# Six image tiles instead of eight embedded ahead of the first projection, in a vision tower on one core

## The chip, the cores and the metric

The kernel runs on one core of one Trainium2 chip, as one launch. The metric is device time in microseconds (us). Three runs of the kernel before took 195.34 us (median), from 195.03 to 196.91.

## The reference

64 images of 3x96x96 are cut into 36 patches of 16x16 each. What is computed, cut to its core (all in float32):

```
h  = concat(cls, patches @ proj_w.T + proj_b) + pos          # 64 x 37 x 192
u  = layernorm(h)
z  = causal_conv3(u @ W_lin.T + b_lin)                       # 576 channels, 3 taps per channel
xs = z[0:192], z[192:384];  v = z[384:576] + u
for i in 0, 1:                                               # filters h_i: window, L1-normalised over channels
    v = v + softmax_channels(xs[i]) * (long_conv(h_i, v) + v * B_i)
h  = h + v + v @ W_out.T + b_out
n  = layernorm(h); logits = n @ weights_in.T                 # 21 nodes
h  = h + sum over a walk of depth 11 of gelu(logit) * weights_out
```

## The kernel before

**Tiles and steps.** The 2304 patch rows are 19 tiles of 126 rows (a leading row holds the class token). `STEPS` are groups of four tiles, g = 0 to 4, the last with three. Each step goes through five chunks of 128 output channels of the first projection, c = 0 to 4. All engines run the same double loop over (g, c), each with its part in program order, and meet through semaphores. No engine changes its order at run time.

**What happens to a tile.** TensorE *embeds* it (line 1007: 6 matmuls that the trace counts as 12), VectorE adds the position (line 728 into `h`) and takes its moments (lines 742 and 744). GpSimd makes the reciprocal deviation for a whole step (`rsqrt`, lines 546 and 549), VectorE *normalises* the tile into `u` (line 754), TensorE *turns* two tiles at a time (lines 1020 and 1024), and ScalarE copies the turned pair into `uTA` and `uTB` (`u_evac`, lines 601 and 602). When both pairs of a step are there, `in_project(g, c)` (line 1041) makes a chunk of 128 channels for the whole step. ScalarE applies the last tap of the short convolution out of PSUM (`last_tap`, line 617), VectorE the other two (`first_taps`, lines 768 and 773). One step later, the gates of a tile are turned back (line 1055), VectorE takes their maxima (line 778), ScalarE the exponentials (line 636), GpSimd scales them (line 565); the v rows are turned (lines 1064 and 1066) and added to `u` by VectorE (lines 784 and 728). Finished pairs go through DRAM and come back in another layout in `VG`.

**Who does what at (g, c).** On TensorE, in this order: `in_project(g, c)`, the turn of a pair of step g+1 (`turned_in`: at c = 2 and 3), the gates and v rows of step g-1 (`BACK`: tile 0 at c = 1, tile 1 at c = 2, tiles 2 and 3 at c = 3), and an embedding of step g+2 (at c = 0 to 3). Tiles 0 to 7 are embedded ahead of the loop. On VectorE: the taps, the normalisations of step g+1 (two tiles at c = 1, two at c = 2), sums, maxima, v rows, and last the position and moments of the tile embedded. On ScalarE: the last tap, `u_evac`, the filter blocks, the exponentials. From projection 15 on (chunk (3, 0)) `in_project` waits until all 19 tiles have been added up (`h_ready`, `TILES`), because it takes over the bank of the embeddings; from tile 8 on each embedding uses that single bank and waits for VectorE to have added the tile before it.

**Filter blocks.** The filters are written to DRAM and read back as strips (lines 487, 364 and 366; SP's queue). ScalarE spreads them into nine Toeplitz blocks (`blocks`, line 629), placed by hand: `BLOCKS_AT` puts block 0 at (0, 3) and block 1 at (0, 4), behind `u_evac` of the same chunk. Block 0 waits on ScalarE until its strip has landed.

**Afterwards.** A short weight product (lines 1109 and 1110), warm-up matmuls (line 991), the long convolution as 256 matmuls (line 1132), output projection, tree walk and stores.

Of the kernel before, what the change touches and what calls it, by code (L numbers as in the profile page):

```python
# [35 lines left out]
TILES = -(-IMAGES * PATCHES // HALF_ROWS)  # L36
# [37 lines left out]
def build(nc, xT, wproj, posb, wlinA, wlinB, convw, woutA, woutB, woutT, filt, fpar, lags, ident, wffi, wffo, out):  # L74
    ctx = ExitStack()
    with ctx:
# [204 lines left out]


        BACK = {1: [0], 2: [1], 3: [2, 3]}
        BLOCKS_AT = {(0, 3): [0], (0, 4): [1], (1, 0): [2], (1, 1): [3], (1, 4): [4, 5], (2, 0): [6], (2, 1): [7], (2, 4): [8]}
        LAST = len(STEPS) - 1
        V_AT = {(LAST, 0): STEPS[-2][:2], (LAST, 1): STEPS[-2][2:], (LAST, 2): STEPS[-1]}
# [4 lines left out]
        def at(g, k):  # L291
            return STEPS[g][k:k + 1] if 0 <= g < len(STEPS) and k >= 0 else []

        def pairs_of(g):
            return list(range(STEPS[g][0] // 2, STEPS[g][-1] // 2 + 1))
# [20 lines left out]

        def turned_in(g, c):

            return pairs_of(g)[c - 2:c - 1] if g < len(STEPS) and c >= 2 else []

        PAIRS = [ts[k:k + 2] for ts in STEPS for k in range(0, len(ts), 2)]

# [211 lines left out]
        def _(pool):  # L534
# [8 lines left out]
            def rsqrt(g, mv_sem, ve_sem, out_sem):  # L543
                ts = STEPS[g]
                pool.wait_ge(mv_sem, ts[-1] + 1)
                nc.gpsimd.tensor_scalar(vareps[:, 0:len(ts)], mv[:, ts[0]:ts[-1] + 1, 1], EPS, None,
                                        ALU.add).then_inc(ve_sem, 1)
                pool.wait_ge(ve_sem, g + 1)
                nc.gpsimd.tensor_tensor(rstd[:, ts[0]:ts[-1] + 1], vareps[:, 0:len(ts)], neghalf[:, 0:len(ts)],
                                        ALU.pow).then_inc(out_sem, 1)  # L550
# [17 lines left out]
            for g in range(len(STEPS)):  # L568
                if STEPS[g][0] < DVE_SCALES:
                    for t in STEPS[g]:  # L570

                        if g + 3 < len(STEPS) and t == STEPS[g][len(STEPS[g + 3]) - 1]:
                            rsqrt(g + 3, mv_ready, ve_ready, rstd_ready)
                        softmax_scale(t)
            pool.wait_ge(gate_ready, DVE_SCALES)
            to_memory(pool, gate_rows, SPLIT, BATCH, D, g_written[0])
            pool.wait_ge(g_written[0], 16)
# [15 lines left out]
        def _(act):  # L593
# [56 lines left out]
            for g in range(len(STEPS) + 1):  # L650
                for c in range(len(ZCH)):
                    if g < len(STEPS):
                        last_tap(g, c)
                    for p in turned_in(g + 1, c):
                        u_evac(p)
                    for n in BLOCKS_AT.get((g, c), []):
                        blocks(n)


                    for t in back(g - 1, c - 1 if len(STEPS) - 2 <= g < len(STEPS) else c):  # L660
                        exponentials(t)
                    for t in at(g + 3, c - 1):
                        if t >= AHEAD + 2 * BATCH:
                            load(t)

            def vT_evac(k):

# [58 lines left out]
        def _(dve):  # L726
# [100 lines left out]
            for t in STEPS[0][2:]:  # L827
                embed(t)
            normalise(STEPS[0], rstd_ready, u_ready)
            for t in STEPS[1]:  # L830
                embed(t)

            dve.wait_ge(w_summed, 1)
# [4 lines left out]
            for g in range(len(STEPS) + 1):  # L838
                for c in range(len(ZCH)):
                    if g < len(STEPS):  # L840
                        first_taps(g, c)
                    for t in at(g + 1, 2 * c - 2) + at(g + 1, 2 * c - 1) if c else []:
                        if t >= USLOTS:

                            dve.wait_ge(vtok_ready, t - USLOTS + 1)
                        normalise([t], rstd_ready, u_ready)
                    for t in back(g - 1, c - 1):
                        inverse_sums(t)
                        if t >= DVE_SCALES:

                            dve.wait_ge(rsum_ready, t + 1)
                            for i in range(ORDERS):
                                e = gates(t)[:, :, i, :]
                                ins = nc.vector.tensor_scalar(e, e, rsum[:, t, i:i + 1], None, ALU.mult)
                            ins.then_inc(gate_last, 1)
                    for t in back(g - 1, c):
                        maxima(t)
                    for t in v_at(g, c):
                        v_tokens(t)
                    for t in at(g + 2, c):  # L860
                        embed(t)


# [121 lines left out]
        def _(pe):  # L985
# [90 lines left out]
                ins = mm(bank[3][0:128, 0:ORDERS * SEQ].rearrange("p (i l) -> p i l", i=ORDERS), ones_sb[:, :],  # L1076
                         fabs[:, c, :, 0:SEQ], start=(c == 0), stop=(c == 1))
            ins.then_inc(norm_all, 1)
            for t in STEPS[0][2:] + STEPS[1]:
                embed(t)  # L1080
            pe.wait_ge(w_rest, 16 * 5)
            pe.wait_ge(ones_ready, 2)
# [6 lines left out]
            for g in range(len(STEPS) + 1):  # L1089
                for c in range(len(ZCH)):  # L1090
                    for n in ahead(g, c):
                        in_project(*divmod(n, len(ZCH)))
                    for p in turned_in(g + 1, c):
                        turn(p, u_ready, uT_ready, uT_copied)
                    for t in back(g - 1, c):
                        turn_gates(t)
                    for t in v_at(g, c):
                        turn_v(t)
                    for t in at(g + 2, c):
                        embed(t)  # L1100


# [174 lines left out]
```

## Time and profile before

| what | value |
|---|---|
| profiled execution, its own time | 195.4 us |
| its span | 193.5 us |
| median of the runs | 195.34 us |
| mean granted TensorE clock | 0.957 of full |
| TensorE matmul busy | 172.1 us (89%) |
| VectorE busy | 126.7 us (65%) |
| ScalarE busy | 79.6 us (41%) |
| GpSimd busy | 49.6 us (26%) |
| DMA read and written | 19.39 MB and 7.31 MB |

The span is what the hardware profiler saw between the first and the last instruction; the execution's own time is 1.9 us longer. Shares of the whole span mix stages with different limits, so a change in the projection stage has to be read from that stage: from about 27 us, where the first projection starts, to about 120 us, where the long convolution starts. Idle time ahead of an instruction stands in square brackets in the timelines, with what ended it.

### The profile page before, as it was taken

To read this page: it belongs to the slowest core of one execution; us is meant where nothing else is said; L and a number is where in the kernel's file an instruction comes from. 1 tells how busy PE (TensorE), PEld (TensorE's weight loads), DVE (VectorE), ACT (ScalarE), POOL (GpSimd) and SP (SyncE) were. 2 spreads that over 40 slices of the span, in tenths; PEclk is the share of its full clock that TensorE was granted. 3 is DMA by queue.
4 is the path that set the end of the run, shared out by engine and by line. 5 is a ranking of instruction groups with operands and counts; after the bars stand their busy time and mean duration, and the time that the engine had idled before them with its cause. 6 is when DMAs were issued, how large, how long until landed. Compare 5 with 4: busy or idle time off the path is not lost.

```text
span 193.5 us, 2907 instructions
## 1 busy us (share of the span) xinstructions
PE 172.1 (89%) x930; PEld 137.1 (71%) x930; DVE 126.7 (65%) x380; ACT 79.6 (41%) x221; POOL 49.6 (26%) x76
## 2 busy tenths in 40 slices
PE   7799969999999999989786589999999979969890
PEld 2599847776778577535565464999999667859780
DVE  4274625874788688869999658049986525667840
ACT  2100023239945984593845540000000189997320
POOL 7502020002004270464663744000000003435200
PEclk9999999999999999999998557999999999999996
DMA  6999588987750608257669898920000000000076
GB/s 203 336 390 403 210 179 171 170 187 202 192 189 2 199 14 210 55 135 192 154 182 252 225 236 238 176 60 0 0 3 0 0 2 0 3 0 0 0 177 214
DMA packets 18564, 26.88 MB, mean 139 GB/s; under 512 B 4564, under 2 KB 13252, under 8 KB 18217
## 3 DMA queue, kind: packets, MB, share of 16 engines
q1 hardware_dynamic: 17750, 24.59, 46.8%
q0 software_dynamic: 656, 1.73, 3.6%
q10 hardware_dynamic: 144, 0.39, 0.8%
q8 instruction: 7, 0.11, 0.3%
q14 instruction: 7, 0.06, 0.1%
HBM read 19.39 MB, written 7.31 MB: 138 GB/s over the span
## 4 chain that ended last, share of the span: by engine, by line
PE 47%; DMA 18%; ACT 13%; DVE 13%; issue 4%; SPq 2%; DVEq 0%; ACTq 0%
PE bank L1132 16%; DMA toep_sb<-filter_rows 9%; PE bank L1007 8%; PE bank L1041 7%; ACT zc L678 5%; DMA filter_rows<-filt_sb 5%; PE bank L991 4%; DMA xbuf<-in_xT 3%; DVE zc L768 3%; ACT toep_sb L629 3%; PE bank L1055 3%; PE bank L1188 3%; DVE zc L773 2%; ACT zc L617 2%; DVE nmax L778 2%
## 5 line engine op out<-in xcount | busy, mean ns | idle before, releaser
L1132 PEld LDWEIGHTS bank<-VG,toep_sb 111*111 111x111 f32 x256 | 31.0, 178 | 1.5 <-issue 0.6
L1132 PE MATMUL bank<-VG,toep_sb 111*111 111x128 f32 (+1 forms) x256 | 32.0, 289 | 0.0
L678 ACT COPY zc<-bank 64x144 f32<-64x144 f32 (+1 forms) x54 | 14.2, 262 | 39.8 <-PE bank L1150 38.5
L565 POOL TENSOR_SCALAR stage<-stage,rsum 127x192 f32<-127x192 f32 x24 | 18.1, 766 | 35.3 <-DVE rsum L790 35.3
L1041 PE MATMUL bank<-uTA,wlinA_sb 128*128 128x504 f32 (+5 forms) x50 | 23.8, 557 | 1.2 <-ACT uTB L602 0.7
L617 ACT ACTIVATE zc<-bank,convw_sb 128x504 f32<-128x504 f32 (+5 forms) x25 | 18.1, 733 | 15.9 <-PE bank L1041 15.9
L1041 PE MATMUL bank<-uTB,wlinB_sb 128*128 128x504 f32 (+5 forms) x50 | 23.9, 559 | 0.0
L768 DVE SCALAR_TENSOR_TENSOR zc<-bank,convw_sb,zc 128x490 f32<-128x490 f32 (+3 forms) x25 | 16.9, 676 | 7.5 <-ACT zc L617 7.5
L1007 PE MATMUL bank<-wproj_sb,VG 128*127 128x192 f32 x120 | 21.0, 327 | 0.6 <-DVE h L728 0.6
L1007 PE MATMUL bank<-wproj_sb,xbuf 128*127 128x192 f32 x108 | 20.0, 336 | 1.5 <-DMA wproj_sb<-in_wproj 0.7
L1007 PEld LDWEIGHTS bank<-wproj_sb,VG 128*127 128x127 f32 x120 | 19.6, 189 | 2.4 <-issue 2.4
L1007 PEld LDWEIGHTS bank<-wproj_sb,xbuf 128*127 128x127 f32 x108 | 18.1, 195 | 3.7 <-issue 1.6
L728 DVE TENSOR_TENSOR zc<-bank,VG 111x512 f32<-111x512 f32 x16 | 11.0, 687 | 10.8 <-DMA VG<-gate_rows 7.7
L636 ACT ACTIVATE stage<-bank,nmax 127x192 f32<-127x192 f32 x28 | 11.5, 418 | 14.2 <-DVE nmax L778 14.2
L728 DVE TENSOR_TENSOR h<-bank,h 127x384 f32<-127x384 f32 (+1 forms) x16 | 8.3, 530 | 13.1 <-PE bank L1163 10.4
L773 DVE SCALAR_TENSOR_TENSOR zc<-bank,convw_sb,zc 128x476 f32<-128x476 f32 (+3 forms) x25 | 16.6, 662 | 0.0
L1041 PEld LDWEIGHTS bank<-uTB,wlinB_sb 128*128 128x128 f32 (+1 forms) x50 | 9.2, 184 | 10.2 <-issue 9.6
L586 POOL TENSOR_SCALAR vareps<-mv 127x2 f32<-127x2 f32 (+1 forms) x10 | 2.5, 251 | 50.2 <-ACT u L698 41.0
L1162 PE MATMUL bank<-woutA_sb,zc 128*127 128x214 f32 x38 | 10.7, 363 | 4.0 <-ACT zc L678 3.9
L1055 PE MATMUL bank<-ident_sb,zc 128*127 128x128 f32 x57 | 10.8, 319 | 3.8 <-ACT stage L636 2.1
L1055 PEld LDWEIGHTS bank<-ident_sb,zc 128*127 128x127 f32 x57 | 9.6, 226 | 6.4 <-issue 4.0
L601 ACT COPY uTA<-bank 128x253 f32<-128x253 f32 (+2 forms) x10 | 3.6, 357 | 19.2 <-PE bank L1024 19.2
(111 smaller groups left out, 278.5 us busy)
## 6 DMA issues: line engine op xcount, KB each, us to landing
VG<-in_xT SPq DMA_DIRECT2D x10, 381.0 KB, 8.6
token_rows<-stage SPq DMA_DIRECT2D x6, 567.0 KB
VG<-token_rows SPq DMA_DIRECT2D x18, 189.0 KB
xbuf<-in_xT SPq DMA_DIRECT2D x8, 381.0 KB, 16.4
toep_sb<-filter_rows SPq DMA_DIRECT2D x3, 660.8 KB
out_rows<-h SPq DMA_DIRECT2D x9, 189.0 KB
toep_sb<-filter_rows SPq DMA_DIRECT2D x3, 327.8 KB
strip_sb<-filter_rows SPq DMA_DIRECT2D x3, 327.8 KB
```

Source lines behind the costliest of these rows:

```text
L565: ins = nc.gpsimd.tensor_scalar(s, s, rsum[:, t, i:i + 1], None, ALU.mult)
L617: nc.scalar.activation(zc[0:m, g % 2, ch, cols], z_bank(n)[0:m, cols], ACT.Identity, bias=convw_sb[0:m, ch, 3:4], scale=convw_sb[0:m, ch, ...
L636: nc.scalar.activation(gates(t)[:, :, i, :], xs_bank(t)[0:ROWS, i * D:(i + 1) * D].rearrange("p (g d) -> p g d", g=GROUPS), ACT.Exp, bias= ...
L678: nc.scalar.copy(to, src[:, g, :, 1:]).then_inc(vT_copied, 1)
L728: return nc.vector.tensor_tensor(o, a, b, op)
L768: nc.vector.scalar_tensor_tensor(dst[:, :, 1:], src[:, :, 0:PATCHES - 1], convw_sb[0:m, ch, 1:2], dst[:, :, 1:], ALU.mult, ALU.add).then_i ...
L773: nc.vector.scalar_tensor_tensor(dst[:, :, 2:], src[:, :, 0:PATCHES - 2], convw_sb[0:m, ch, 0:1], dst[:, :, 2:], ALU.mult, ALU.add).then_i ...
L1007: ins = mm(tok_bank(t)[0:ROWS, 0:D], images(t)[:, c * ROWS:(c + 1) * ROWS], wproj_sb[:, c, :], start=(c == 0), stop=(c == KCH - 1))
L1041: ins = mm(z_bank(n)[0:m, cols], w[0:rows, c0:c0 + m], src[0:rows, g % 2, cols], start=a, stop=not a)
L1055: ins = nc.tensor.transpose(xs_bank(t)[0:ROWS, c * 128:(c + 1) * 128], zc[:, g % 2, c, rows_of(t)], ident_sb[:, :])
L1132: ins = mm(y_block(n)[:, :, j:j + wide], toep[i][:, d, :], V3[:, :, d:d + wide], start=True, stop=True)
L1162: mm(dst, vTA[s % 2][:, cols], woutA_sb[:, :], start=True, stop=False)
```

## The change

Tiles 6 and 7 are no longer embedded ahead of the loop, on TensorE and on VectorE. The loop's embeddings follow a table, `EMBED_AT`: tiles 6 and 7 at (0, 0) and (0, 1), 8 and 9 at (0, 3) and (0, 4); 10, 11, 12, 13 at the same four chunks of step 1; 14, 15, 16, 17 at those of step 2, with tile 18 behind tile 17 at (2, 4). The chunk c = 2 embeds nothing. The pairs of steps 1 to 3 are normalised at c = 2 and 3 (were: 1 and 2) and turned and copied at c = 3 and 4 (were: 2 and 3). For the last step, g+1 = 4, both stay where they were. GpSimd makes the reciprocal deviations of step g+3 behind all four scalings of step g (was: ahead of the last of them, or of the third tile for step 4). ScalarE's load of tile 18 moves from (1, 3) to (2, 1). The filter blocks, the projections and everything behind chunk (2, 4) keep their places.

```diff
+        EMBED_AT = {(g, c): [t] for g in range(3) for c, t in zip((0, 1, 3, 4), range(BATCH * (g + 2) - 2, BATCH * (g + 2) + 2))}
+        EMBED_AT[2, 4].append(TILES - 1)
...
         def turned_in(g, c):
-            return pairs_of(g)[c - 2:c - 1] if g < len(STEPS) and c >= 2 else []
+            first = 2 if g == LAST else 3
+            return pairs_of(g)[c - first:c - first + 1] if g < len(STEPS) and c >= first else []
+
+        def normalised_at(g, c):
+
+            k = 2 * (c - (1 if g + 1 == LAST else 2))
+            return at(g + 1, k) + at(g + 1, k + 1)
...
                     for t in STEPS[g]:
-                        if g + 3 < len(STEPS) and t == STEPS[g][len(STEPS[g + 3]) - 1]:
-                            rsqrt(g + 3, mv_ready, ve_ready, rstd_ready)
                         softmax_scale(t)
+                    if g + 3 < len(STEPS):
+                        rsqrt(g + 3, mv_ready, ve_ready, rstd_ready)
...
-                    for t in at(g + 3, c - 1):
-                        if t >= AHEAD + 2 * BATCH:
-                            load(t)
+                    if (g, c) == (2, 1):
+                        load(TILES - 1)
...
-            for t in STEPS[1]:
+            for t in STEPS[1][:2]:
                 embed(t)
...
-                    for t in at(g + 1, 2 * c - 2) + at(g + 1, 2 * c - 1) if c else []:
+                    for t in normalised_at(g, c):
...
-                    for t in at(g + 2, c):
+                    for t in EMBED_AT.get((g, c), []):
                         embed(t)
...
-            for t in STEPS[0][2:] + STEPS[1]:
+            for t in STEPS[0][2:] + STEPS[1][:2]:
                 embed(t)
...
-                    for t in at(g + 2, c):
+                    for t in EMBED_AT.get((g, c), []):
                         embed(t)
```

## Rows read from the trace of the kernel before

**Rows 1.** Stretches: us, then PE, PEld, DVE, ACT, POOL busy, PEclk, DMA, GB/s

```profile
20.00:27.40 7.40, 5.59 (x36) 5.12 (x36) 3.35 (x16) 1.26 (x4) 1.28 (x2) 1.00 0.68 187
27.40:44.60 17.20, 17.19 (x76) 12.36 (x77) 10.87 (x32) 5.71 (x9) 0.30 (x2) 1.00 0.89 174
44.60:64.40 19.80, 19.57 (x97) 14.53 (x96) 15.42 (x46) 14.24 (x29) 4.00 (x5) 1.00 0.49 137
64.40:82.00 17.60, 17.55 (x85) 12.56 (x84) 13.71 (x41) 11.44 (x22) 6.11 (x9) 1.00 0.48 127
82.00:104.60 22.60, 18.83 (x84) 11.54 (x82) 20.76 (x68) 15.03 (x47) 12.33 (x18) 1.00 0.69 176
```

**Rows 2.** The chain of waits, 24 to 86 us: start, length, what

```profile
24.78 18.21 DMA toep_sb<-filter_rows
43.01 2.33 ACT toep_sb L629
45.99 2.22 ACT toep_sb L629
...
55.72 1.99 PE bank L1007 x12
```

**Rows 3.** Timeline of ScalarE, chunks (0, 3) and (0, 4)

```profile
41.69 0.37 ACT L602 COPY uTB<-bank 64x252 f32<-64x252 f32 x1
43.01 2.33 ACT L629 ACTIVATE toep_sb<-toep_sb,lags_sb 111x2368 f32<-111x2368 f32 x1 [0.95 <-DMA toep_sb<-filter_rows]
45.24 0.76 ACT L617 ACTIVATE zc<-bank,convw_sb 85x505 f32<-85x505 f32 x1
```

**Rows 4.** Timeline of TensorE, the start of the loop

```profile
20.20 4.14 PE L1007 MATMUL bank<-wproj_sb,VG 128*127 128x192 f32 x24 [0.37 <-DVE h L728]
24.18 0.52 PE L1084 MATMUL bank<-wffi_sb,ones_sb 128*128 128x21 f32 x4
...
27.41 1.11 PE L1041 MATMUL bank<-uTA,wlinA_sb 128*128 128x505 f32 x2 [0.72 <-ACT uTB L602]
```

**Rows 5.** Timeline of TensorE, projections (1, 0) and (3, 0)

```profile
44.65 1.01 PE L1041 MATMUL bank<-uTA,wlinA_sb 128*128 128x504 f32 x2
...
82.03 1.01 PE L1041 MATMUL bank<-uTA,wlinA_sb 128*128 128x504 f32 x2
```

**Rows 6.** Timeline of VectorE, taps, addition, normalisation, maxima; taps of (3, 0)

```profile
48.90 0.73 DVE L768 SCALAR_TENSOR_TENSOR zc<-bank,convw_sb,zc 128x490 f32<-128x490 f32 x1 [1.25 <-ACT zc L617]
...
50.39 0.35 DVE L728 TENSOR_TENSOR h<-bank,pos_sb 127x192 f32<-127x192 f32 x1
...
53.28 0.66 DVE L754 TENSOR_SCALAR u<-h,mv,rstd 127x192 f32<-127x192 f32 x2
53.86 0.55 DVE L778 TENSOR_REDUCE nmax<-bank 127x2 f32<-127x384 f32 x1
...
86.23 0.73 DVE L768 SCALAR_TENSOR_TENSOR zc<-bank,convw_sb,zc 128x490 f32<-128x490 f32 x1 [0.16 <-ACT zc L617]
```

**Rows 7.** Timeline of GpSimd, the second instruction of `rsqrt`

```profile
44.53 1.04 POOL L549 TENSOR_TENSOR rstd<-vareps,neghalf 127x4 f32<-127x4 f32 x1
```

**Rows 8.** DMA issues: the load of tile 18, KB, us from issue to landing

```profile
xbuf<-in_xT ACTq DMA_DIRECT2D x1, 381.0 KB, 3.2
```

**Rows 9.** Stretches of TensorE alone: us, busy, granted clock, DMA, GB/s

```profile
104.00:105.00 1.00, 0.70 (x4) 1.00 0.87 278
105.00:106.00 1.00, 1.00 (x4) 0.55 0.88 270
...
118.00:120.00 2.00, 2.00 (x5) 0.81 0.81 246
```

**Rows 10.** Timeline of TensorE at both clocks

```profile
104.30 0.35 PE L1064 MATMUL bank<-ident_sb,zc 128*127 128x128 f32 x1 [1.50 <-DVE stage L728]
...
114.28 5.91 PE L991 MATMUL bank<-wproj_sb 128*128 128x512 f32 x8
...
151.88 1.90 PE L991 MATMUL bank<-wproj_sb 128*128 128x512 f32 x4
```

## The prediction, made before the changed kernel was run

> **What bounds the kernel now.** I read the engines' busy time by stretch first, then the chain of waits, then the timelines of the single engines.
>
> The stretches show a change of limit [rows 1]. From 27.4 us, where the first projection starts, to 82.0 us, where projection (3, 0) starts, TensorE is busy 54.3 of 54.6 us. VectorE is busy 40.0 us there. From 82.0 to 104.6 us it is the other way: VectorE 20.8 of 22.6 us, TensorE 18.8. So up to (3, 0) every microsecond that TensorE gets more, or idles, moves the end; behind it VectorE's chain carries the shift.
>
> The chain of waits adds a fact that the sums hide: it enters this stage through a DMA. The filter strips land at 42.99 us, ScalarE starts block 0 at 43.01, and only later does the chain go over to TensorE and its embeddings [rows 2]. ScalarE stood 0.95 us before that block [rows 3]. Everything queued behind block 0 on ScalarE is pinned to the strips' landing, whatever TensorE does.
>
> **Part 1, ahead of the loop.** Without tiles 6 and 7, line 1084 and the two turns follow tile 5 directly. Tile 6 began at 20.20 after an idle 0.37, so tile 5 ended at 19.83, and line 1084 began at 24.18 [rows 4]: 24.18 - 19.83 = 4.35 us. Their other inputs are there: the four normalised tiles of step 0 were older than tile 4's addition. The first projection moves from 27.41 to 23.06. VectorE's 2 x 1 us for these tiles moves into the loop, where it has room [rows 1].
>
> **Part 2, chunks (0, 3) and (0, 4): what the lead meets.** The strips do not depend on any embedding: they come from the filter path. Their landing stays at 43.0. With the lead, TensorE is through projection (0, 3) at 33.8, with only tiles 6 and 7 between; it waits for the normalisation of tiles 4 and 5, now one chunk later, to about 35.35, turns pair 2 (0.44), embeds tile 8, projects (0, 4) to 39.4, turns pair 3 and embeds tile 9, to 41.85. ScalarE comes to block 0 at 36.5 and stands until 43.0. Before, pair 3 was copied out *ahead* of block 0 (41.69 + 0.37) [rows 3]; now its copy stands behind it, at (0, 4). Projection (1, 0) needs that copy. ScalarE: 43.01 + 2.23 to the last tap at 45.24 [rows 3], + 0.66 to the next instruction, + 0.60 for the two copies = 46.5. Projection (1, 0) starts at 46.57 instead of 44.65 [rows 5]: **+1.9 us**, and TensorE idles 4.7 us ahead of it. The lead of 4.35 us is gone there.
>
> **Part 3, the work still to do.** Before, seven embeddings (12 to 18) stood between projections (1, 0) and (3, 0). Now it is nine (10 to 18). One takes 1.99 us in the chain [rows 2]. TensorE had 0.3 us idle in this stretch [rows 1], so nothing swallows them: 2 x 1.98 = **+3.95 us**.
>
> **Part 4, new waits at (1, 3) and (2, 3).** Chunk c = 2 has no embedding, and its normalisation has moved to that chunk. From the end of projection (g, 2) TensorE has some 0.5 us of gates and v rows and one projection of 1.69, 2.2 us, before it wants the pair. The pair needs 0.2 us to ScalarE's start, a tap of 0.77, taps on VectorE of 50.39 - 48.90 = 1.49 and a normalisation of 0.66 [rows 6], 3.15 us: a wait of 0.95. Then gates 3 wait for the exponentials of tile 1, whose maxima (0.55 [rows 6]) stand behind the normalisation: about 0.65 more. 1.6 us twice is 3.2 us; less the 0.3 idle that was there, **+2.9 us**. Their bounds are 0 and 3.2. I take nearly all, as both waits are in program order.
>
> **Part 5, chunk (2, 4).** Tile 18 needs tile 17's addition, which stands on VectorE behind the taps of (2, 4); these wait on ScalarE behind the exponentials of tiles 6 and 7. TensorE waits about 1.0 us there, then 0.6 us for tile 18's addition, because projection (3, 0) wants all 19: **+1.6 us** (0 to 2).
>
> **Given back.** Before, VectorE began the taps of (3, 0) 86.23 - 82.03 = 4.2 us behind that projection's start [rows 5, 6], since ScalarE was still at (2, 4) and its block 8. Now ScalarE has caught up: 1.69 + 0.2 + 0.77 + 0.05 = 2.7. That gives back **1.5 us**.
>
> **Costed at nothing.** GpSimd's `rsqrt` (1.04 us plus a quarter [rows 7]) for step 3 ends before the taps of (2, 2), for step 4 before those of (3, 1), even behind tile 7's scaling; without that cover up to 1 us each. Tile 18's load landed 3.2 us after issue [rows 8] and now has three chunks. SP's queue stands at read-zero until tile 13 is embedded, (1, 4) instead of (1, 1); the second pair's write is ready only about then. Write-backs of pair 3 come some 3 us later, their slot is wanted 8 us later.
>
> **Sum.** 1.9 + 3.95 + 2.9 + 1.6 - 1.5 = 8.85 us from the first taps of step 3 on. Behind it nothing is changed and VectorE has next to no idle time to absorb it.
>
> **The clock.** In this trace the granted clock fell to half (1.2 of 2.4 GHz) at 105 us, after TensorE had done only short transposes and stood idle for 1.50 us, and came back within 118 to 120, some 5 us into the wide warm-up matmuls [rows 9, 10]. Eight of those took 5.75 us from first start to the next line's; four at full clock took 1.73 by the same reading, so 3.46 for eight: one low stretch costs 2.3 us. The new idle time of 4.7 us ahead of projection (1, 0) is longer than any inside the stage now. I expect one low stretch there; 0.25 us of it hides behind block 1 on ScalarE: +2.05. Bounds: 0, and three times 2.3 if the waits of part 4, in which TensorE has only transposes for 3 us, drop it as well.
> The Trainium skill (TensorE: Matmul & The Clock Gate, Part 1: The HAM clock gate) says that "the default state is throttled, and activity releases the throttle", and that idle time brings the low clock back. By it the change pays the low stretch on top of its 8.85 us; without it the sum would be 204.25.
>
> **Forecast.** 195.4 (the profiled execution, 0.06 above the median) + 8.85 + 2.05 = **206.3 us**, 0.38.
>
> **Rivals.**
> *No low clock*: the same queues, the clock stays up: 195.4 + 8.85 = 204.3. For it: projections paused for 3.2 us about 24 to 27.4 without a fall. 0.27.
> *Several low stretches*: 206.3 + 2.3 = 208.6. 0.12.
> *The waits of parts 4 and 5 are hidden* (VectorE or ScalarE sooner there than I put them): 1.9 + 3.95 - 1.5 = 4.4, 199.8. Against it: each follows from one engine's order. 0.14.
> *Absorbed*: VectorE, 14.6 us idle from 27.4 to 82.0 [rows 1], catches up with all but about 0.5 us behind (3, 0): 195.9. Against it: only 1.8 us idle from 82 to 104.6 [rows 1]. 0.04.
> *Faster, the lead survives*: the two postponed embeddings fall into TensorE's 3.8 idle us between 82 and 104.6 [rows 1], and the 4.35 us reach the end: 191.0. It decides at block 0: the strips would have to land by 36.5 rather than 43.0, and `h_ready` of all tiles would have to hold nothing at (3, 0). Both speak against it. 0.05.
>
> **Range and chances.** From 199.5 to 209.5 it leaves out the two last rivals and a tail above. About 1% (2 us) is what a measurement can tell from no change. Slower by over 1%: 0.38 + 0.27 + 0.12 + 0.14 = 0.91, put at 0.90; within: 0.05; faster: 0.05.
>
> **What would show it.** Part 1: the first line 1041 at 23.1. Part 2: block 0 still at 43.0 with some 6.5 us idle ahead of it, line 1041 of (1, 0) at 46.6 behind an idle 4.7 ended by a copy of line 602. Part 4: line 1020 waiting for line 754 by about 0.9 us at (1, 3) and (2, 3). Part 5: the last line 1007 waiting for line 728, and projection (3, 0) at 92.4 (warm) or 94.5. Clock: half from about 46. What would make it wrong: block 0 earlier than 43, or idle time on TensorE under 1 us before (1, 0).

## The result, and the profile after

The changed kernel takes 211.93 us (median of four runs, 210.68 to 212.59) against 195.34 for the kernel before: 1.082 times, 95% interval 1.075 to 1.090. The prediction had the sign and most of the mechanisms; 16.6 us were lost and not 10.9, and 212 lies outside its range. A ratio that stands with an interval compares the faster executions alone (those more than 1.5% above a kernel's fastest are left out) while a median is of all of them, so the two can differ by about a per cent. The profiled execution took 212.1 us, its span is 210.0 us (before 193.5). Line numbers of the changed kernel are 8 or 9 higher.

I read the stages first. All five are stretches of the changed kernel, with the columns of [rows 1]:

```profile
42.00:47.00 5.00, 0.49 (x4) 0.20 (x2) 0.13 (x2) 3.14 (x4) 0.00 (x0) 0.82 0.81 193
47.00:70.00 23.00, 21.21 (x91) 14.78 (x92) 15.75 (x47) 13.98 (x30) 4.30 (x6) 0.89 0.37 109
70.00:96.00 26.00, 22.28 (x103) 16.66 (x102) 17.11 (x53) 14.59 (x31) 7.30 (x11) 0.93 0.42 104
96.00:105.00 9.00, 8.18 (x30) 5.04 (x31) 4.61 (x13) 2.19 (x3) 4.10 (x6) 1.00 0.74 186
105.00:120.00 15.00, 12.25 (x63) 8.39 (x61) 14.51 (x51) 9.09 (x32) 6.52 (x9) 1.00 0.40 101
```

TensorE, which had idled 0.3 us between the first projection and (3, 0), is idle 4.5 us from 42 to 47 and another 5.5 us from 47 to 96, and the granted clock is below full in three stretches (0.82, 0.89 and 0.93). From 105 us VectorE is full again, as it was in [rows 1]: that stage is only shifted.

TensorE's timeline names the waits:

```profile
23.43 1.11 PE L1049 MATMUL bank<-uTA,wlinA_sb 128*128 128x505 f32 x2 [0.72 <-ACT uTB L611]
...
47.41 2.05 PE L1049 MATMUL bank<-uTA,wlinA_sb 128*128 128x504 f32 x2 [4.91 <-ACT uTB L611]
49.25 1.89 PE L1049 MATMUL bank<-uTB,wlinB_sb 128*128 128x504 f32 x2
50.93 2.65 PE L1015 MATMUL bank<-wproj_sb,VG 128*127 128x192 f32 x12
...
62.51 0.44 PE L1028 MATMUL bank<-ident_sb,u 127*128 127x127 f32 x2 [0.81 <-DVE u L762]
...
86.34 0.69 PE L1028 MATMUL bank<-ident_sb,u 127*128 127x127 f32 x2 [3.45 <-DVE u L762]
...
96.28 2.19 PE L1015 MATMUL bank<-wproj_sb,xbuf 128*127 128x192 f32 x12 [0.55 <-DVE h L736]
99.01 1.08 PE L1049 MATMUL bank<-uTA,wlinA_sb 128*128 128x504 f32 x2 [0.54 <-DVE h L736]
```

The first row is the lead (27.41 before [rows 4]). The second is where it is lost: projection (1, 0) starts at 47.41 behind 4.91 us of idle time, and runs at half clock (2.05 and 1.89 for what takes 1.01). At 86.34 stands the one row that the prediction does not have: the turn at (2, 3) waits 3.45 us, not 0.95. The last row is projection (3, 0), 17.0 us later than before [rows 5].

ScalarE's timeline has the cause of both large waits:

```profile
43.86 2.32 ACT L638 ACTIVATE toep_sb<-toep_sb,lags_sb 111x2368 f32<-111x2368 f32 x1 [6.73 <-DMA toep_sb<-filter_rows]
46.09 0.75 ACT L626 ACTIVATE zc<-bank,convw_sb 85x505 f32<-85x505 f32 x1
...
46.99 0.36 ACT L611 COPY uTB<-bank 64x252 f32<-64x252 f32 x1
...
79.36 0.42 ACT L645 ACTIVATE stage<-bank,nmax 127x192 f32<-127x192 f32 x1 [0.91 <-DVE nmax L786]
79.37 3.89 ACTq L655 DMA_DIRECT2D xbuf<-in_xT  x1
...
83.31 0.77 ACT L626 ACTIVATE zc<-bank,convw_sb 128x504 f32<-128x504 f32 x1 [3.04 <-PE bank L1049]
```

Block 0 starts at 43.86 as the strips land, behind 6.73 us of idle time, and the copy of pair 3 ends at 47.35. At 79.37 comes tile 18's load, now at (2, 1): its *issue* alone takes 3.89 us of ScalarE's queue. The last tap of (2, 2) stands behind it. The row's bracket names TensorE's projection as releaser, but that projection had ended at 82.89, and the tap began 0.4 us later, when the issue was over at 83.26. SP's queue shows what the load met:

```profile
74.92 2.02 SPq L401 DMA_DIRECT2D VG<-token_rows  x3
77.05 1.83 SPq L422 DMA_DIRECT2D VG<-token_rows  x3
```

The first row is the reads of the first pair (189 KB each), the second is read-zero (three reads of 48 KB that repeat a row of zeros); their last issue ended 0.5 us before the load's began. The kernel before issued the same load at 62.99, 9 us ahead of SP's reads (71.95); SP's next issue there, a write, came 0.7 us behind it:

```profile
62.99 0.38 ACTq L646 DMA_DIRECT2D xbuf<-in_xT  x1
```

The ledger at the start of projection (3, 0), with both kernels read from the start of block 0 (43.01 and 43.86), since the strips' landing shifts from run to run: 39.0 us before [rows 3, 5], 55.15 us after, +16.1. Of this: projection (1, 0) later behind block 0, 44.65 - 43.01 = 1.64 against 3.55, +1.9; the low clock on the first projection and embedding, (3.52 - 1.69) + (2.48 - 1.95) = +2.4; two embeddings +3.95; the waits at (1, 3), 0.81 and 0.58, +1.4; at (2, 3) 3.45 and the low clock behind it, in which turn, gates and v rows take 3.1 instead of 1.5 us, +5.05; at (2, 4) +1.1; less the 0.3 us of before. That is 15.5; the last 0.6 us are small slower starts that I did not assign.

### The profile page after: what moved, and what is told of

The parts are those of the page before. It is cut to its first block, busy times and chain, and to the rows that moved or that the text cites. A ratio compares the mean times of both kernels' runs of the same rounds, so it can differ in the third digit from the quotient of the medians.

```text
span 210.0 us, 2907 instructions
## 1 busy us (share of the span) xinstructions
PE 175.5 (84%) x930; PEld 138.1 (66%) x930; DVE 126.9 (60%) x380; ACT 80.5 (38%) x221; POOL 49.5 (24%) x76
## 4 chain that ended last, share of the span: by engine, by line
PE 52%; DMA 17%; DVE 12%; ACT 11%; issue 4%; SPq 1%; DVEq 0%
PE bank L1140 15%; PE bank L1049 12%; PE bank L1015 9%; DMA toep_sb<-filter_rows 9%; ACT zc L686 5%; DMA filter_rows<-filt_sb 4%; PE bank L999 4%; DMA xbuf<-in_xT 3%; DVE zc L776 3%; PE bank L1196 2%; PE bank L1063 2%; DVE nmax L786 2%; DVE zc L781 2%; PE bank L1170 1%; ACT zc L626 1%
## 5 line engine op out<-in xcount | busy, mean ns | idle before, releaser
L1049 PE MATMUL bank<-uTA,wlinA_sb 128*128 128x504 f32 (+5 forms) x50 | 24.9, 581 | 6.2 <-ACT uTB L611 5.6
L1015 PE MATMUL bank<-wproj_sb,xbuf 128*127 128x192 f32 x108 | 20.5, 341 | 2.1 <-DMA wproj_sb<-in_wproj 0.8
L1015 PE MATMUL bank<-wproj_sb,VG 128*127 128x192 f32 x120 | 21.6, 332 | 0.0
L1015 PEld LDWEIGHTS bank<-wproj_sb,VG 128*127 128x127 f32 x120 | 20.2, 194 | 1.9 <-issue 1.9
L781 DVE SCALAR_TENSOR_TENSOR zc<-bank,convw_sb,zc 128x476 f32<-128x476 f32 (+3 forms) x25 | 16.6, 663 | 0.0
L1063 PEld LDWEIGHTS bank<-ident_sb,zc 128*127 128x127 f32 x57 | 8.9, 204 | 8.3 <-issue 5.8
L555 POOL TENSOR_SCALAR vareps<-mv 127x4 f32<-127x4 f32 (+1 forms) x5 | 1.2, 234 | 55.8 <-DVE mv L752 55.8
L1063 PE MATMUL bank<-ident_sb,zc 128*127 128x128 f32 x57 | 10.0, 297 | 4.9 <-ACT stage L645 3.0
```

Source lines behind the costliest of these rows:

```text
L781: nc.vector.scalar_tensor_tensor(dst[:, :, 2:], src[:, :, 0:PATCHES - 2], convw_sb[0:m, ch, 0:1], dst[:, :, 2:], ALU.mult, ALU.add).then_i ...
L1015: ins = mm(tok_bank(t)[0:ROWS, 0:D], images(t)[:, c * ROWS:(c + 1) * ROWS], wproj_sb[:, c, :], start=(c == 0), stop=(c == KCH - 1))
L1049: ins = mm(z_bank(n)[0:m, cols], w[0:rows, c0:c0 + m], src[0:rows, g % 2, cols], start=a, stop=not a)
L1063: ins = nc.tensor.transpose(xs_bank(t)[0:ROWS, c * 128:(c + 1) * 128], zc[:, g % 2, c, rows_of(t)], ident_sb[:, :])
```

## The experiments

All times are medians of the runs; a ratio is against the kernel before, run beside it, whose median lay between 195.0 and 196.8 us. Since single runs of one kernel differ by 1 to 5 us and block 0 starts between 41.8 and 43.9 us (45.5 in c2), I also read each profile from block 0 to projection (3, 0), called D: 39.0 before, 55.15 in the changed kernel. D is one profile for each kernel.

### e1: tile 18's load on SP

```diff
                 if p == 1:
                     read_zero(sp)
+                    load(TILES - 1)
...
-                    if (g, c) == (2, 1):
-                        load(TILES - 1)
```

> The changed kernel (212.1 us in its profiled execution), with tile 18's load issued by SP behind its read-zero instead of by ScalarE at (2, 1). In the changed kernel that issue held ScalarE's queue for 3.89 us. Theory A, the stall of the issue is on the path: TensorE's wait of 3.45 us before the turn at (2, 3) falls to about 0.9, the low clock behind it (86 to 90 us) goes, and the time falls by 2.5 + 1.6 = about 4 us, to 208. Rival, the wait there belongs to the later normalisation alone: the time falls by under 1 us.

Measured: 205.16 us (203.13, 203.34, 206.97 and 207.68; the kernel before had 196.79 beside it; 1.043 is the ratio of these medians, without an interval), D = 49.7. TensorE:

```profile
45.33 1.11 PE L1048 MATMUL bank<-uTA,wlinA_sb 128*128 128x504 f32 x2 [1.76 <-ACT uTB L612]
...
79.37 0.43 PE L1027 MATMUL bank<-ident_sb,u 127*128 127x127 f32 x2 [0.82 <-DVE u L761]
80.94 0.57 PE L1062 MATMUL bank<-ident_sb,zc 128*127 128x128 f32 x3 [0.58 <-ACT stage L646]
```

The wait at (2, 3) is 0.82 us, what was predicted for it, and the clock stays up. The rival falls. SP's own issue of the load, right behind read-zero, is short:

```profile
74.58 0.59 SPq L482 DMA_DIRECT2D xbuf<-in_xT  x1
```

It landed 6.5 us after the start of its issue, and so did ScalarE's load in the changed kernel. Part of the 5.5 us in D is something else: in this execution the clock fell early, between 22 and 27 us, in the lead that is thrown away anyway, and stayed up at (1, 0). Without that 2.4 us the load is worth 3.1 in D. The median fell by 6.8 us, more than the 4 expected; block 0 starting 2.1 us sooner in this profile (41.77) and the clock are in it.

### e2: the load one chunk later on ScalarE

```diff
-                    if (g, c) == (2, 1):
+                    if (g, c) == (2, 2):
                         load(TILES - 1)
```

> The changed kernel with tile 18's load one chunk later on ScalarE, at (2, 2), when SP has no transfers to issue. Theory A1, the 3.89 us come from the meeting with SP's three zero-row transfers (issued 77.05 to 78.88): the issue takes about 0.4 us as in the kernel before, and the time falls by about 4 us, as in the run with the load on SP. Rival A2, an issue on ScalarE's queue at this stage costs near 4 us wherever it stands: time within 1 us of the changed kernel.

Measured: 207.76 us, 1.052 (1.043 to 1.060), D = 52.4, 2.7 less than the changed kernel.

```profile
83.40 0.38 ACTq L655 DMA_DIRECT2D xbuf<-in_xT  x1
```

The same instruction, on the same engine, takes 0.38 us where SP has nothing to issue: it is the meeting that costs, not the place in ScalarE's order as such. Rival A2 falls. The clock stretch at (1, 0) is there again. By the medians the gain is 4.2 us, of which block 0 starting 1.35 us sooner (42.51) explains what D does not show.

### e5: the kernel before with only the load moved

```diff
-                    for t in at(g + 3, c - 1):
-                        if t >= AHEAD + 2 * BATCH:
-                            load(t)
+                    if (g, c) == (2, 1):
+                        load(TILES - 1)
```

> The kernel before, with the one edit that tile 18's load stands on ScalarE at (2, 1) instead of (1, 3). Theory A1, the issue is long only where it meets SP's transfers: in the kernel before SP issues from 71.6 to 77.1 us, and ScalarE would come to the load at about 74.3, so that it meets them too: the issue takes 2 to 4 us and the time rises by 1 to 3.5 us, as the last tap of (2, 2) stands behind it. Rival, the move itself is free and the 3.89 us are something of the changed kernel: within 0.5 us of the kernel before.

Measured: 201.74 us, 1.034 (1.025 to 1.042): this one line costs the kernel before 6.7 us. The price came another way than either theory said. The issues of ScalarE, and of SP:

```profile
73.55 0.37 ACTq L646 DMA_DIRECT2D xbuf<-in_xT  x1
```

```profile
72.02 2.06 SPq L392 DMA_DIRECT2D VG<-token_rows  x3
74.17 1.83 SPq L413 DMA_DIRECT2D VG<-token_rows  x3
```

and on TensorE

```profile
79.90 3.51 PE L1006 MATMUL bank<-wproj_sb,xbuf 128*127 128x192 f32 x12 [4.53 <-DMA xbuf<-in_xT]
```

The load was issued in 0.37 us, while SP was issuing the first pair's reads and just ahead of read-zero (74.17), but landed only at 79.9, 6.3 us after issue instead of 3.2 [rows 8]. Tile 18 is embedded at (2, 2) here; TensorE waited 4.53 us for it, and half clock followed (3.51 for 1.99). TensorE stood ready at 75.37, so with a landing after 3.2 us, at 76.75, it would still have waited some 1.4 us (an estimate from these rows): that much is the later place, and about 3.1 us are the slow landing. The low clock behind the wait is the rest.

So beside SP's reads the load lands late in every order that was run: 5.6 to 6.8 us after the start of its issue in twelve profiles, from ScalarE or from SP, against 3.1 to 3.4 in the five where it stood clear of them. The long issue is a second effect. It shows only where ScalarE issues behind read-zero; the pair's reads alone (here) did not bring it, and SP's own queue (e1) did not show it. Why ScalarE's issue is held there, no run shows.
The Trainium skill (DMA: Bandwidth & Descriptors, Issuing engines are not separate DMA queues) says that transfers of SP, ScalarE and GpSimd run on the same 16 DMA engines and interleave; the late landing beside SP's reads, 6.3 instead of 3.2 us, agrees with that.

### e3: warm-up matmuls in the wait

```diff
                     for t in EMBED_AT.get((g, c), []):
                         embed(t)
+                    if (g, c) == (0, 4):
+                        warm_up(5, rewarm, into=3)
```

> The changed kernel with five warm-up matmuls (ten in the trace, 128x512, some 4.3 us) in TensorE's wait ahead of projection (1, 0), into an unused bank. It adds work and removes no wait. Theory B, the low clock behind the wait costs 2.4 us: clock stays full from 43 to 53, the first projection takes 1.7 instead of 3.5 us, and the time falls by 2 to 2.4 us. Rival, the low clock is hidden behind ScalarE's block 1: no change within 0.5 us.

Measured: 209.12 us, 1.063 (1.054 to 1.072), 2.8 less than the changed kernel, D = 54.0. The granted clock (columns of [rows 9]):

```profile
44.00:50.00 6.00, 5.89 (x22) 1.00 0.77 174
50.00:56.00 6.00, 6.00 (x30) 1.00 0.77 233
```

In the changed kernel it was 0.60 and 0.83 in these stretches. Useless work made the kernel faster; the two intervals (1.075 to 1.090 for the changed kernel) do not overlap. In the profiles the turn at (1, 3) comes 2.25 us sooner behind block 0 (16.4 against 18.65), the price predicted for one low stretch. Of that, 1.2 us are given back at (2, 3), where the clock falls for longer.

### e4: the copy ahead of block 0

```diff
-        BLOCKS_AT = {(0, 3): [0], (0, 4): [1], (1, 0): [2], (1, 1): [3], (1, 4): [4, 5], (2, 0): [6], (2, 1): [7], (2, 4): [8]}
+        BLOCKS_AT = {(0, 4): [0, 1], (1, 0): [2], (1, 1): [3], (1, 4): [4, 5], (2, 0): [6], (2, 1): [7], (2, 4): [8]}
```

> The changed kernel with block 0 placed with block 1 at (0, 4), so that the copy of pair 3 no longer stands behind the strips' landing. Theory C, that order makes the wait: projection (1, 0) starts at about 42.5 instead of 47.4, the idle 4.9 us and the low clock go. ScalarE then has both blocks to do (43.9 to 48.4) before the last tap of (1, 0), which comes at 48.4 instead of 51.2, so the time falls by about 2.8 us plus what is left of the lead where TensorE is the limit: 3 to 6 us, to 206 to 209. Rival, ScalarE's two blocks in a row only move the wait: under 1.5 us.

Measured: 207.19 us, 1.051 (1.042 to 1.061), D = 53.6.

```profile
49.69 3.36 PE L1015 MATMUL bank<-wproj_sb,VG 128*127 128x192 f32 x12 [2.63 <-DVE h L736]
```

Projection (1, 0) no longer waits, but the embedding one chunk on waits 2.63 us for VectorE, which waits for ScalarE behind two blocks, and the low clock comes with it (3.36 for 1.99). The gain in D is 1.55, not 3 to 6: most of the wait moved. The median fell by 4.7 us, more than D accounts for; the earlier start of block 0 in that execution (42.47) is 1.4 of it, the rest is open. Theory C holds for where the wait comes from, not for what taking it away is worth.

### e6: eight tiles ahead again

```diff
         EMBED_AT[2, 4].append(TILES - 1)
+        EMBED_AT[0, 0], EMBED_AT[0, 1] = [], []
...
-            for t in STEPS[1][:2]:
+            for t in STEPS[1]:
                 embed(t)
```

> The changed kernel with tiles 6 and 7 embedded ahead of the loop again, as before; all else stays changed, and (0, 0) and (0, 1) embed nothing. The embeddings inside the loop behind (1, 0) are the same nine. Theory D, work taken out of the stretch ahead of block 0 is worth nothing: the same start of projection (1, 0) at 47.4, with an idle time of about 1 us instead of 4.9 ahead of it; so the time is that of the changed kernel less the low clock there, 2 to 2.4 us: 209.8. Rival, the lead of 4 us is kept somewhere: the time rises by 1.5 to 4 us.

Measured: 208.50 us, 1.071 (1.059 to 1.082), D = 52.4.

```profile
45.94 1.11 PE L1050 MATMUL bank<-uTA,wlinA_sb 128*128 128x504 f32 x2 [2.58 <-ACT uTB L612]
```

Projection (1, 0) starts 3.55 us behind block 0, to the hundredth where it did with six ahead, at full clock. It waits 2.58 us there and not the 1 us expected, as block 0 itself started 1.5 us sooner in this execution (42.39). Four microseconds of TensorE's work put back ahead of block 0 cost nothing, and the kernel is 3.4 us *faster*, which D has as 2.75, mostly the low stretch. Theory D holds: the lead was worth nothing.

### e7: the embedding ahead of the turn at c = 3

```diff
+                    if c == 3:
+                        for t in EMBED_AT.get((g, c), []):
+                            embed(t)
                     for p in turned_in(g + 1, c):
                         turn(p, u_ready, uT_ready, uT_copied)
...
-                    for t in EMBED_AT.get((g, c), []):
+                    for t in EMBED_AT.get((g, c), []) if c != 3 else []:
                         embed(t)
```

> The changed kernel with one order turned on TensorE: at chunk c = 3 the embedding stands ahead of the turn and the gates instead of behind them, so that it fills the wait for the normalisation. Theory E, the waits of part 4 cost what the trace shows (0.81 + 0.58 at (1, 3), 3.45 and 1.6 of low clock at (2, 3)): the embedding hides about 2 us of each: the time falls by 1.4 + 2 + most of the low clock = 4 to 5 us, to 207.5. Rival, the pair's later turn and gates put the maxima and exponentials of tiles 2 and 3 back by the same 2 us and VectorE becomes late: under 1.5 us.

Measured: 209.60 us, 1.073 (1.064 to 1.083), D = 53.9, 1.3 less than the changed kernel (2.3 by the medians). The rival's side is nearer. The wait moved to the next embedding:

```profile
69.26 2.19 PE L1015 MATMUL bank<-wproj_sb,VG 128*127 128x192 f32 x12 [1.40 <-DVE h L736]
...
91.93 2.19 PE L1015 MATMUL bank<-wproj_sb,xbuf 128*127 128x192 f32 x12 [1.39 <-DVE h L736]
```

With the turn and gates later, VectorE's maxima and additions are later, and tile 13 and tile 17 wait for them.

### e8: three mends together

The edits of e1, e4 and e7 in one kernel.

> The changed kernel with three mends together: tile 18's load on SP, blocks 0 and 1 both at (0, 4), the embedding at c = 3 ahead of the turn. If the waits add up as the ledger has them (wait and clock ahead of (1, 0), the issue on ScalarE, the waits of part 4), what is left over the kernel before is the two embeddings moved behind block 0 less what the lead now brings, and the waits at (2, 4): 197 to 201 us. Rival, one queue stays the limit whatever is mended: above 204.

Measured: 203.61 us, 1.037 (1.025 to 1.049), D = 50.2, about what e1 alone has (49.7). The two are not quite alike: here a low stretch lies inside D, and e1's fell in the lead.

```profile
49.59 4.18 PE L1014 MATMUL bank<-wproj_sb,VG 128*127 128x192 f32 x12 [3.78 <-DVE h L735]
...
65.78 2.19 PE L1014 MATMUL bank<-wproj_sb,VG 128*127 128x192 f32 x12 [1.39 <-DVE h L735]
```

The first row takes 4.18 us instead of 1.99, so by this one profile the orders of e4 and e7 could be worth about 2 us beside the load. Against the kernel before beside them, the medians of e1 and e8 stand level (1.043 and 1.044), so this stays open. The waits that they took away come back at the next embeddings (3.78 and 1.39). The forecast of 197 to 201 was too good.

### e9: no empty chunk

```diff
-        EMBED_AT = {(g, c): [t] for g in range(3) for c, t in zip((0, 1, 3, 4), range(BATCH * (g + 2) - 2, BATCH * (g + 2) + 2))}
-        EMBED_AT[2, 4].append(TILES - 1)
+        EMBED_AT = {divmod(t - 6, 5): [t] for t in range(6, TILES)}
```

(beside e1's edit, the load on SP)

> The changed kernel with tile 18's load on SP and with no chunk left out of the embeddings: tiles 6 to 10 at (0, 0) to (0, 4), 11 to 15 in step 1, 16 to 18 at (2, 0) to (2, 2). The normalisations, turns and block 0 stay as changed. Theory F, after the load is mended what remains is the spacing: tile 10 now runs in the wait ahead of (1, 0) (one embedding of 1.98 us fewer behind it), the waits at c = 3 stay only where the embedding at c = 2 does not cover them, and the double embedding and its two waits at (2, 4) (0.7 + 0.5) go. So 2 + 1.4 + 1.4 + 1.2 = 6 us less than the run with the load on SP alone: 199 us, some 4 above the kernel before, which are projection (1, 0)'s late start and one embedding. Rival, the one bank of the embeddings makes every one wait for VectorE: less than 3 us gained.

Measured: 208.99 us, 1.069 (1.062 to 1.076), a miss by 10 us.

```profile
85.45 3.15 PE L1013 MATMUL bank<-wproj_sb,xbuf 128*127 128x192 f32 x12 [4.05 <-DMA xbuf<-in_xT]
...
97.53 2.04 PE L1047 MATMUL bank<-uTA,wlinA_sb 128*128 128x504 f32 x2 [2.79 <-ACT uTB L611]
```

Tile 18, now at (2, 2), waits 4.05 us for its image, issued by SP at 79.08 behind read-zero. The spacing was not tested by this run; f1 does that.

### f3: load on SP and warm-up matmuls

The edits of e1 and e3 in one kernel.

> The changed kernel with two mends: tile 18's load on SP, and the five warm-up matmuls in the wait ahead of projection (1, 0). If the issue of the load (5 to 6 us against the strips' landing in the single run) and the low clock (2.2) are separate terms, 16.6 us of loss fall to about 8.5 to 9: 204 us, which is the sum of the prediction without a low clock. Rival, the mends overlap: the time is that of the load on SP alone, 205 or above.

Measured: 206.32 us, 1.050 (1.040 to 1.059), D = 50.5. The warm-up matmuls ran on past the copy here: projection (1, 0) starts at 48.21, 4.52 us behind block 0 instead of 3.55. Less these 0.97 us, D is 49.5, e1's value. So with load and low clock away, 10.5 us are left at projection (3, 0), where the prediction's parts 2 to 5 sum to 10.35. The median does not show the gain in time that I expected (204): it is 5.6 under the changed kernel, and by its median not better than e1. The medians do not settle whether the two mends add up; the profiles suggest it.

### f2: two short embeddings

```diff
+                n_parts = 1 if t in (10, 11) else KCH
-                for c in range(KCH):
+                for c in range(n_parts):
```

> As the run with both mends, but tiles 10 and 11 are embedded with one of their six matmul steps each (their rows are incomplete; this part of the computation is left out), to price TensorE's work between projections (1, 0) and (3, 0). 2 x 5/6 x 1.95 = 3.25 us less work. Theory, every microsecond of TensorE's work there is on the path: 3 us or more less than that run. Rival, the path there goes through ScalarE and VectorE (last taps, taps) and TensorE only follows: under 1.5 us.

The two edits of f3 stand beside this one. Measured: 205.79 us, 1.052 (1.044 to 1.059), D = 49.4 against 49.5 in f3 as corrected: next to nothing for 3.25 us less work (five of the six matmul steps of tiles 10 and 11 are left out). TensorE:

```profile
52.18 0.56 PE L1015 MATMUL bank<-wproj_sb,VG 128*127 128x192 f32 x2 [0.36 <-DVE h L735]
...
58.98 0.63 PE L1028 MATMUL bank<-ident_sb,u 127*128 127x127 f32 x2 [2.24 <-DVE u L761]
59.40 0.63 PE L1032 MATMUL bank<-ident_sb,u 127*64 127x127 f32 x2
59.82 1.70 PE L1063 MATMUL bank<-ident_sb,zc 128*127 128x128 f32 x6
```

The turn at (1, 3) comes 15.2 us behind block 0, in e1 16.4: only 1.2 us of the 3.25 arrive there, as the wait for the normalisation has grown from 0.8 to 2.24 us. Then the clock fell (1.70 for six gate matmuls that took 0.83 in the kernel before), and most of the 1.2 was given back. ScalarE is busy without a gap with its last taps and blocks from 43.8 to 54.1 us in this run; it is the limit there as soon as TensorE has less to do. So the rival is the nearer one for tiles 10 and 11.

### f1: one embedding at each chunk of step 2

```diff
         EMBED_AT = {(g, c): [t] for g in range(3) for c, t in zip((0, 1, 3, 4), range(BATCH * (g + 2) - 2, BATCH * (g + 2) + 2))}
-        EMBED_AT[2, 4].append(TILES - 1)
+        EMBED_AT.update({(2, c): [14 + c] for c in range(5)})
```

(beside the two edits of f3)

> As the run with both mends, with tiles 14 to 18 one at each chunk of step 2, so that (2, 2) is no longer empty and (2, 4) has one embedding instead of two. Theory of parts 4 and 5: the waits at (2, 3) (0.8 + 0.6) are covered by the embedding at (2, 2), and the two at (2, 4) shrink by 0.7: 2 us less than that run, 202. Rival, tile 18's image or VectorE's addition comes no sooner and the wait moves: under 0.7 us.

Measured: 202.10 us (201.62 to 202.79), 1.036 (1.032 to 1.041). That is 4.2 less than f3 by the medians and 2.6 less by the ratios; D = 46.9, 2.6 less than f3's 49.5. No wait is left at (2, 3), and one of 0.61 us before (3, 0). In f3 the waits of step 2 were 0.81 + 0.58 + 0.71 + 0.54 = 2.6 us, of which 0.61 is left here. So the empty chunk and the double embedding cost 2.0 to 2.6 us, somewhat less than the 1.6 + 1.6 that parts 4 and 5 had for step 2.

### c1, c2, c3: the opposite change, on the kernel before

c1 embeds tile 8 between the two turns ahead of the loop and every later tile one place sooner:

```diff
-            for p in range(2):
-                turn(p, u_ready, uT_ready, uT_copied)
+            turn(0, u_ready, uT_ready, uT_copied)
+            embed(2 * BATCH)
+            turn(1, u_ready, uT_ready, uT_copied)
...
-                    for t in at(g + 2, c):
+                    for t in later(g, c):
```

(`later(g, c)` is tile 4(g + 2) + c + 1 for c = 0 to 3)

> The kernel before with the opposite change: tile 8 embedded ahead of the loop, between the two turns, in the idle 2.3 us there (24.2 to 27.4), and the later tiles one place sooner. Theory D from the other side: only work put into idle time ahead of the first projection shortens the stretch in which TensorE is the limit: the first projection 0.95 us later, one embedding of 1.99 us fewer behind it, 1.0 us gained by (3, 0): 194.3. Rival, block 0 and the blocks behind it on ScalarE hold projection (1, 0) and the last tap where they were, and TensorE only waits there: no change within 0.5 us.

Measured: 201.25 us, 1.031 (1.026 to 1.036). Slower too:

```profile
54.66 3.56 PE L1011 MATMUL bank<-wproj_sb,xbuf 128*127 128x192 f32 x12 [3.14 <-DMA xbuf<-in_xT]
```

Tile 14, one place sooner, waits 3.14 us for its image, and the clock falls once more (3.56 for 1.99): 4.7 of the 5.2 us by which D grew (44.2). In the kernel before it was embedded at 55.56 without a wait, some 0.9 us behind this landing.

c2 adds the blocks' new places, c3 has them alone:

```diff
-        BLOCKS_AT = {(0, 3): [0], (0, 4): [1], (1, 0): [2], (1, 1): [3], (1, 4): [4, 5], (2, 0): [6], (2, 1): [7], (2, 4): [8]}
+        BLOCKS_AT = {(0, 3): [0], (1, 0): [1], (1, 1): [2], (1, 4): [3, 4], (2, 0): [5], (2, 1): [6], (2, 4): [7], (3, 0): [8]}
```

> As the run with tile 8 ahead, and the filter blocks spread: block 1 from (0, 4) to (1, 0) and the others one place later, the last at (3, 0). In the kernel before ScalarE was busy from 43.0 to 52.9 and took the last tap of (1, 0) at 48.12, 1.8 us behind projection (1, 0)'s end; with block 1 behind that tap it comes at 46.5 or sooner. Expected: the full 1.0 us, 0.3 us of TensorE's waits more: 194.0. Rival, block 8 at (3, 0) stands in the stage in which VectorE is the limit and delays it: 195.5 to 196.

Measured: 200.84 us, 1.024 (1.017 to 1.031). Tile 14 waits again, but 1.55 us and at full clock, and D is 40.9, only 1.9 more than before. In this execution the first projection (30.97) came 2.7 us later than in c1 and block 0 (45.52) 2.7 us later; that is the larger part of the loss here, and nothing that was run explains it.

> The kernel before with the spread blocks alone. TensorE idled 0.3 us from 27.4 to 82.0, so it can give 0.2 to 0.3 us: 195.1, no change that can be measured. Rival, block 8 at (3, 0) delays VectorE's stage by up to 1.2 us: 196.5.

Measured: 194.90 us over 12 runs, 0.996 (0.993 to 0.9995): between nothing and 0.7% faster than the kernel before. It is the only version here that is not slower, and its gain is about as small as was expected (0.2 to 0.3 us).

## Why the prediction was wrong in size

- *What bounds the kernel, and part 1*: right. The lead came (23.43 us; 23.1 predicted) and VectorE's stage was only shifted.
- *Part 2*: right. Block 0 at 43.86 behind 6.73 us idle (43.0 and 6.5), the wait 4.91 us (4.7), projection (1, 0) 1.9 us later behind block 0. e6 shows that nothing of the lead counted. The landing came 0.85 us later in this execution; others of the changed order have it from 41.8 on, so that looks like scatter of a transfer and not an effect.
- *Part 3*: two embeddings at full price fit the ledger of TensorE's time, but the claim behind it, that every microsecond of its work up to (3, 0) is on the path, fell for tiles 10 and 11: f2 took 3.25 us away and got about a third of it, since ScalarE, with its last taps and blocks, is as long there.
- *Part 4*: right at (1, 3), 0.81 + 0.58 (1.6 predicted), and by e1 also at (2, 3), 0.82 + 0.58.
- *Part 5*: 0.55 + 0.54 = 1.1 instead of 1.6; the two waits are there, and the first is half as long.
- *Given back*: right. The taps of (3, 0) began 2.77 us behind the projection (2.7).
- *The clock*: one low stretch behind the wait ahead of (1, 0), at the predicted price (2.4; 2.3). It is not the same in each execution: in e1 and f3 it fell at the 3.2 us pause before the first projection instead, where it is free. The rule of the Trainium skill (TensorE: Matmul & The Clock Gate, Part 1: The HAM clock gate) that idle time brings the low clock back agrees with 0.60 granted from 44 to 50 us here; the wait of 3.45 us at (2, 3) brought it back a second time. Idle time alone does not decide it: before the first projection the 3.2 us pause was followed by a fall in e1, f3 and c3 and not in the other profiles that have this pause, and the 1.50 us that stood ahead of the fall in the kernel before [rows 10] are there again in the changed kernel (1.49 at 120.28) at full clock.
- *Costed at nothing*: **the step that failed.** I gave tile 18's load its landing time (3.2 us) and three chunks of room, and looked at neither how long its issue holds ScalarE's queue nor what SP issues at that moment. The same paragraph has SP's queue standing at read-zero until (1, 4), but does not ask when these reads are issued then: at 77.05, in chunk (2, 1), where the change puts the load. The image landed in time for its embedding, though after 6.5 us and not 3.2; its issue took 3.89 us with the last tap of (2, 2) behind it. That and the second low stretch that it caused are worth 2.7 to 3.1 us in D by e2 and e1, and 3.65 us in the ledger above (3.45 + 1.6 in place of 0.82 + 0.58). e5 shows that the same line costs the kernel before 6.7 us, by the later place and the late landing.

From the taps on the shift is not constant, as the sum has it. In times from the start of the span it is +16.98 us at projection (3, 0), +15.55 at the first taps of step 3 [rows 6], +14.24 at the first warm-up matmul (128.52 against 114.28 [rows 10]), and +16.3 at the start of the long convolution. The warm-up matmuls and a wait of 1.43 us that the profile calls "issue" take 7.8 us instead of 5.75. In the program the long convolution stands behind waits for the v rows, which SP reads back from DRAM. First the kernel before, then the changed one:

```profile
110.34 6.13 SPq L392 DMA_DIRECT2D VG<-v_rows  x6
```

```profile
127.27 5.12 SPq L401 DMA_DIRECT2D VG<-v_rows  x6
```

The last of these reads was issued by 116.47 and 132.39, and the convolution starts 3.6 and 3.9 us later. So the 1.43 us are probably the wait for the v rows; no experiment moved them.

The sum of the predicted terms was 8.85 + 2.05; with 3.1 more it is 14.0 of the 16.6. The rest is spread, and no run isolates it: the later start of block 0 (0.85), the small slower starts of the ledger (0.6), and the 0.7 us between the taps and the long convolution.

## What to carry to other kernels

Work taken out ahead of a point that a transfer pins buys nothing, and comes back at full price behind it, so first find in the chain of waits where a DMA enters. When an instruction is moved past other queues' work, ask of a DMA issue not only when it lands but what the other queues issue at that moment, how long it can hold its engine, and what stands behind it there. A wait that two engines share tends to move when one order is turned (e4, e7); count the chain behind it before counting the gain.

## What the runs showed of the hardware that I had not expected

- One and the same issue of a 381 KB load on ScalarE's queue took 0.37 to 0.38 us in six profiles, in one of them (e5) beside the first pair's reads, and 2.78 to 3.89 us in the five profiles where the last issue of SP's read-zero had ended 0.4 to 0.5 us earlier. On SP's own queue, right behind read-zero, the issue took 0.59 us. Beside these reads it landed after 5.6 to 6.8 us, in whatever order, instead of 3.1 to 3.4.
- A wait on TensorE costs its length and then, often, some 2 us more at half clock (2.4 us behind the 4.91 us of the changed kernel, nothing behind the 2.58 us of e6); ten useless matmuls in the wait gave those back (e3, 2.8 us by the medians).
- In the kernel before alone, image loads of one size (381 KB) land 3.2 to 26.5 us after issue. Tile 14's image came at 54.7 us in c1, and the kernel before embeds that tile less than 1 us later. So its order stands between two landings, the strips' and this one, and neither direction was free.
